# Two fused transformer layers: a new order of four engines, and block-diagonal values written by four strided DMAs

### What is the reference?

```python
# layer 0: x + gate * (softmax-routed mix of 3 experts), with one attention to the context ("prototypes")
# layer 1:
h = ln(x) * (1 + sc_msa) + sh_msa
x = x + self_attn(h) * g_msa            # windows of 64, shifted by 32, 16 heads of 8
h = ln(x) * (1 + sc_mca) + sh_mca
q = (h @ w_q + b_q)                     # 16 heads, D = 8
k, v = split(ctx @ w_kv + b_kv)
scores = q @ k.T / sqrt(8)              # 128 x 120 for each head
top_s, top_i = top_k(scores, 16)
o = softmax(top_s) @ v[top_i]           # done here as a masked softmax over all 120 keys
x = x + (o @ w_co + b_co) * g_mca
x = x + swiglu(ln(x) * (1 + sc_mlp) + sh_mlp) * g_mlp
```

### What does the change do?

Three buffers become two: vcB, its VectorE copy and the semaphore of that copy are gone, and SyncE instead issues four DMAs that write the blocks of `vbdc` from vcM, one for each place n of a head in its group of four, in pieces of D = 8 numbers (32 bytes). They are issued after the window keys and ahead of `x_to_M` and the cross keys. The steps of GpSimd, VectorE, ScalarE and TensorE are put in another order, the product with the values is split from the transposition of the shares, and TensorE gets five matmuls on the identity in each round (fourteen in the second, as before).

```diff
--- before.py
+++ after.py
@@ -97,7 +97,7 @@
         k0T = sb("k0T", C, 2, LC)
         kcT = sb("kcT", C, 2, LC)
         v0 = sb("v0", LC, 2, C)
-        vcA, vcM, vcB = sb("vcA", LC, 2, C), sb("vcM", LC, 2, C), sb("vcB", LC, 2, C)
+        vcA, vcM = sb("vcA", LC, 2, C), sb("vcM", LC, 2, C)
         m0, nm0, l0, r0 = sb("m0", L, 2), sb("nm0", L, 2), sb("l0", L, 2), sb("r0", L, 2)
         P0 = sb("P0", L, 2, LC)
         P0n = sb("P0n", L, 2, LC)
@@ -220,7 +220,7 @@
 
         mv0_ok, m0_ok, nm0_ok, r0_ok, rm_ok, re_ok, rs_ok = sems("mv0_ok m0_ok nm0_ok r0_ok rm_ok re_ok rs_ok")
         rr_ok, pr_ok, dl_ok, x1_ok, mv1_ok, x1w_ok, r1_ok = sems("rr_ok pr_ok dl_ok x1_ok mv1_ok x1w_ok r1_ok")
-        o1T_ok, xA_ok, mv2_ok, vbdc_ok, x3_ok, mv3_ok, x4_ok = sems("o1T_ok xA_ok mv2_ok vbdc_ok x3_ok mv3_ok x4_ok")
+        o1T_ok, xA_ok, mv2_ok, x3_ok, mv3_ok, x4_ok = sems("o1T_ok xA_ok mv2_ok x3_ok mv3_ok x4_ok")
 
         st0_ok, st1_ok, st2_ok, st3_ok, z0_ok, z1_ok, z2_ok = sems("st0_ok st1_ok st2_ok st3_ok z0_ok z1_ok z2_ok")
         z3_ok, t0_ok, t1_ok, t2_ok, lc_ok, rc_ok = sems("z3_ok t0_ok t1_ok t2_ok lc_ok rc_ok")
@@ -355,13 +355,17 @@
 
             def values_to_M(w):
                 sp.wait_ge(vcA_ok, after(w, 1))
-                sp.wait_ge(v_b, after(w - 1, 16))
+                sp.wait_ge(v_b, after(w - 1, 64))
                 sp.dma_start(vcM[:, :, :], vcA[:, :, :]).then_inc(v_m, 16)
 
-            def values_to_B(k):
+            def values_to_blocks(k):
                 sp.wait_ge(v_m, after(k, 16))
-                sp.wait_ge(vbdc_ok, after(k - 1, 1))
-                sp.dma_start(vcB[:, :, :], vcM[:, :, :]).then_inc(v_b, 16)
+                sp.wait_ge(zero_ok, N_ZERO)
+                sp.wait_ge(pe_o2, after(k - 1, 2))
+                for n in range(4):
+                    sp.dma_start(diagonal(vbdc, 0, LC, (32 + D) * n, [[4 * 32, 2 * NG], [1, D]]),
+                                 vcM[:, :, :].rearrange("p b (g j d) -> p (b g) j d", j=4, d=D)[:, :, n, :]) \
+                        .then_inc(v_b, 16)
 
             def x_to_M(w):
                 sp.wait_ge(xA_ok, after(w, 1))
@@ -391,11 +395,10 @@
                         ln_columns()
                         bias_rows()
                         later_weights()
-                if 2 in live:
-                    values_to_B(i2)
                 if 1 in live and i1 > 0:
                     window_keys(i1)
                 if 2 in live:
+                    values_to_blocks(i2)
                     x_to_M(i2)
                 if 1 in live:
                     cross_keys(i1)
@@ -538,14 +541,15 @@
                     normalise(mv2_ok, ln2_ok, z2_ok, xA, mv2, ln2, z2, EPS1, i2)
                 if 3 in live:
                     shift(i3, 1, 3)
+                    keep_top(i3, 1, 2)
                     shift_top(i3, 1)
-                    keep_top(i3, 1, 2)
                     keep_top(i3, 1, 3)
-                    widen(i3, 1)
                     divide(i3, 0)
                 if 1 in live:
                     pool.wait_ge(pe_z1, after(i1 - 1, 1))
                     normalise(mv1_ok, ln1_ok, z1_ok, x1, mv1, ln1, z1, EPS1, i1)
+                if 3 in live:
+                    widen(i3, 1)
                 if 2 in live:
                     shift(i2, 0, 0)
                 if 3 in live:
@@ -749,14 +753,6 @@
                 dve.wait_ge(r1_ok, after(w, 1))
                 v.tensor_tensor(o1T[:, :, :], two(bank(5, C, 0, TP)), r1[:, :, :], ALU.mult).then_inc(o1T_ok, 1)
 
-            def cross_values(j):
-
-                dve.wait_ge(v_b, after(j, 16))
-                dve.wait_ge(pe_o2, after(j - 1, 2))
-                v.tensor_copy(diagonal(vbdc, 0, LC, 0, [[4 * 32, 2 * NG], [32 + D, 4], [1, D]]),
-                              vcB[:, :, :].rearrange("p b (g j d) -> p (b g) j d", j=4, d=D)) \
-                    .then_inc(vbdc_ok, 1)
-
             def x_after_window(w):
                 dve.wait_ge(pe_y1t, after(w, 1))
                 dve.wait_ge(x_m, after(w - 1, 16))
@@ -778,17 +774,17 @@
             def body(i, live):
                 i1, i2, i3 = i - 1, i - 2, i - 3
                 if 2 in live:
-                    window_shift(i2, 2)
                     window_shift(i2, 3)
                 if 3 in live:
                     top16(i3, 1, 1)
+                    if live == range(3, DEPTH):
+                        x_after_swiglu(i3 - 1)
                 if 1 in live:
                     if live == range(2):
                         fold()
                     router_max(i1)
                 if 3 in live:
                     softmax_sum(i3, 0)
-                    cross_values(i3)
                 if 1 in live:
                     router_norm(i1)
                     if live == range(2):
@@ -804,12 +800,11 @@
                     top16(i3, 1, 3)
                 if 1 in live:
                     experts(i1, 0)
-                if 3 in live:
-                    softmax_sum(i3, 1)
-                if 1 in live:
                     experts(i1, 1)
                     residual(i1)
                     stats(x1_ok, st1_ok, mv1_ok, x1, st1, mv1, i1)
+                if 3 in live:
+                    softmax_sum(i3, 1)
                 if 2 in live:
                     top16(i2, 0, 0)
                 if 0 in live:
@@ -836,7 +831,8 @@
                         conditions()
                 if 1 in live:
                     window_shift(i1, 1)
-                if 3 in live:
+                    window_shift(i1, 2)
+                if 3 in live and live != range(2, DEPTH):
                     x_after_swiglu(i3)
 
             iterations(body)
@@ -1112,38 +1108,39 @@
                     pcT_copy(i3, 2)
                 if 1 in live:
                     gate_tanh(i1)
+                if 3 in live:
+                    exps(i3, 1, 2)
                 if 1 in live:
                     z_copy(i1, 0)
                 if 3 in live:
                     pcT_copy(i3, 3)
                 if 1 in live:
                     z_copy(i1, 1)
-                if 3 in live:
-                    exps_top(i3, 1)
-                    exps(i3, 1, 2)
                 if 2 in live:
                     act.wait_ge(modw_ok, after(i2, 1))
                     act.wait_ge(pe_z2, after(i2, 1))
                     modulated(2, h2T_ok, h2T, 5, of_window)
+                if 3 in live:
+                    oc_copy(i3, 0)
+                    exps(i3, 1, 3)
+                if 2 in live:
                     queries_copy(i2)
                 if 3 in live:
-                    exps(i3, 1, 3)
-                    oc_copy(i3, 0)
-                if 3 in live:
+                    exps_top(i3, 1)
                     pcT_copy(i3, 4)
+                if 2 in live:
+                    scores_copy(i2, 0)
+                if 3 in live:
                     pcT_copy(i3, 5)
-                if 2 in live:
-                    scores_copy(i2, 0)
-                if 3 in live:
                     pcT_copy(i3, 6)
                     pcT_copy(i3, 7)
+                if 2 in live:
+                    scores_copy(i2, 1)
                 if 1 in live:
                     act.wait_ge(pe_z1, after(i1, 1))
                     act.wait_ge(pe_v1, after(i1 - 1, 1))
                     act.wait_ge(modi_ok, after(i1, 1))
                     modulated(1, h1T_ok, h1T, 2, of_in)
-                if 2 in live:
-                    scores_copy(i2, 1)
                 if 3 in live:
                     oc_copy(i3, 1)
                 if 2 in live:
@@ -1300,12 +1297,14 @@
             def cross_values(j, b):
 
                 if b == 0:
-                    pe.wait_ge(vbdc_ok, after(j, 1))
+                    pe.wait_ge(v_b, after(j, 64))
                 pe.wait_ge(pcT_ok, after(j, 8, 4 * b + 4))
                 for n in range(4):
                     for gq in range(NG):
                         r = mm(ps[32 * gq:32 * gq + 32, 512 * OC_BANK[b]:512 * OC_BANK[b] + L],
                                vbdc[:, b * NG + gq, n, :], pcT[:, 4 * gq + n, :], n == 0, n == 3)
+
+            def shares_of_cross(j, b):
                 pe.wait_ge(rcw_ok, after(j, 2, b + 1))
                 back_to(bank(OC_BANK[b], C, L, 2 * L), rcw[:, :, :].rearrange("p h d -> p (h d)")).then_inc(pe_o2, 1)
 
@@ -1571,6 +1570,7 @@
                     gate_T(i1)
                 if 3 in live:
                     cross_values(i3, 0)
+                    shares_of_cross(i3, 0)
                 if 2 in live:
                     pe.wait_ge(y1T_ok, after(i2, 2))
                     pe.wait_ge(h2T_ok, after(i2, 2))
@@ -1584,26 +1584,30 @@
                     cross_scores(i2, 2)
                 if 3 in live:
                     probs_T(i3, 6)
+                if 2 in live:
+                    cross_scores(i2, 3)
+                if 3 in live:
                     probs_T(i3, 7)
                 if 1 in live:
                     pe.wait_ge(t2_ok, after(i1, 2, 1))
-                    if live == range(2):
```

(26 more changed lines are left out.)

### What does the profiler show before the change?

How to read it: one execution, slowest core, us unless ns; L and a number is a source line. 1 busy time by engine, 2 the same in 40 slices (tenths; PEclk the granted TensorE clock), 3 DMA queues, 4 the chain that set the end, 5 groups by cost and what they waited for, 6 DMA issues and landing times.

```text
span 510.8 us, 12106 instructions
## 1 busy us (share of the span) xinstructions
PE 426.6 (84%) x3729; PEld 313.0 (61%) x3729; DVE 369.5 (72%) x1976; ACT 338.7 (66%) x801; POOL 268.9 (53%) x436
## 2 busy tenths in 40 slices
PE   6996897898888888989989798988898975876475
PEld 6785573577466746775669466955685554534353
DVE  1222549879897989896979699969796989485800
ACT  2254655577898679966797689767985783456324
POOL 5203115454766376646664577456737674556532
PEclk9699896689999999997899799978997898559559
DMA  8200001010101010101010101010010001000000
GB/s 245 92 0 23 20 1 34 23 28 2 33 22 40 3 31 23 39 2 32 23 28 15 31 11 26 28 31 10 22 44 1 9 23 55 0 2 10 10 2 11
DMA packets 21034, 13.86 MB, mean 27 GB/s; under 512 B 6100, under 2 KB 20490, under 8 KB 20970
## 3 DMA queue, kind: packets, MB, share of 16 engines
q1 hardware_dynamic: 18370, 9.67, 7.1%
q0 software_dynamic: 592, 2.03, 1.2%
q10 hardware_dynamic: 2008, 1.38, 1.0%
HBM read 6.06 MB, written 1.05 MB: 14 GB/s over the span
## 4 chain that ended last, share of the span: by engine, by line
PE 46%; DVE 15%; ACT 15%; issue 13%; POOL 8%; DMA 1%; SPq 1%; POOLq 0%; ACTq 0%; DVEq 0%
PE ps L1216 36%; PE ps L1219 10%; DVE S L664 3%; DVE Sb L671 3%; DVE top L661 2%; ACT u L945 2%; DVE top L667 2%; ACT E_ L911 2%; POOL E_ L472 2%; DVE st L650 1%; POOL ln L445 1%; ACT L1017 1%; POOL z L448 1%; ACT sa L939 1%; DMA rowt<-in_L_xcond_e_b 1%
## 5 line engine op out<-in xcount | busy, mean ns | idle before, releaser
L491 POOL TENSOR_TENSOR E_<-E_,Sb 128x480 f32<-128x480 f32 x64 | 76.8, 1206 | 51.2 <-ACT E_ L911 48.6
L472 POOL TENSOR_TENSOR E_<-S,top 128x480 f32<-128x480 f32 x64 | 63.9, 999 | 31.0 <-DVE top L661 30.6
L661 DVE MAX8 top<-S 128x8 f32<-128x120 f32 x256 | 52.7, 268 | 26.9 <-ACT S L953 26.9
L671 DVE MATCH_REPLACE8 Sb<-top,S 128x120 f32<-128x120 f32 x256 | 65.6, 268 | 0.0
L664 DVE MATCH_REPLACE8 S<-top,S 128x120 f32<-128x120 f32 x256 | 65.6, 268 | 0.0
L1219 PE MATMUL ps<-ident,E_ 128*120 128x128 f32 (+1 forms) x262 | 50.2, 341 | 11.6 <-ACT ocu L920 9.3
L1219 PEld LDWEIGHTS ps<-ident,E_ 128*120 128x120 f32 (+1 forms) x262 | 39.5, 172 | 26.4 <-ACT ocu L920 11.9
L667 DVE MAX8 top<-S 128x8 f32<-128x120 f32 x256 | 53.1, 270 | 0.0
L906 ACT COPY pcT<-ps 120x512 f32<-120x512 f32 x64 | 37.4, 589 | 10.7 <-PE ps L1219 10.6
L953 ACT ACTIVATE S<-ps 128x480 f32<-128x480 f32 x64 | 35.8, 577 | 12.4 <-PE ps L1216 11.7
L1216 PE MATMUL ps<-kbdc,qcT 32*128 32x480 f32 x128 | 42.0, 796 | 1.1 <-ACT qcT L1060 0.7
(11 more groups left out here) (215 smaller groups left out, 1042.9 us busy)
## 6 DMA issues: line engine op xcount, KB each, us to landing
kbdc<-kcT SPq DMA_DIRECT2D x128, 7.5 KB
kbd<-k1T SPq DMA_DIRECT2D x112, 8.0 KB
ew<-in_L_xcond_e_w ACTq DMA_DIRECT2D x1, 1152.0 KB
xM<-xA SPq DMA_DIRECT2D x8, 128.0 KB, 2.1
xB<-xM SPq DMA_DIRECT2D x8, 128.0 KB
c<-in_ctx SPq DMA_DIRECT2D x8, 120.0 KB, 2.2
vcM<-vcA SPq DMA_DIRECT2D x8, 120.0 KB, 2.6
vcB<-vcM SPq DMA_DIRECT2D x8, 120.0 KB, 2.5
```

What stands on the lines that cost most here:

```text
L472: g.tensor_tensor(E_[:, b, h:h + 4, :], S[:, b, h:h + 4, :], top[:, b, h:h + 4, 0:1].to_broadcast([L, 4, LC]), ALU.subtract) \
L491: g.tensor_tensor(E_[:, b, h:h + 4, :], E_[:, b, h:h + 4, :], Sb[:, b, h:h + 4, :], ALU.mult) \
L661: v.max(top[:, b, h, 0:8], S[:, b, h, :]).then_inc(max1_ok, 1)
L671: v.match_replace(Sb[:, b, h, :], top[:, b, h, 8:16], S1[:, h % 4, :], GONE).then_inc(rep2_ok, 1)
```

### How fast was the old version?

| | |
|---|---|
| median of 3 runs | 512.56 us (511.09 to 513.58) |
| the profiled execution | 512.59 us, span 510.8 us |
| busy: PE / DVE / ACT / POOL | 426.6 / 369.5 / 338.7 / 268.9 us |
| mean granted TensorE clock | 0.872 |
| DMA packets | 21034, under 512 B 6100 |
| chain that ended last | PE 46%, DVE 15%, ACT 15%, issue 13%, POOL 8% |

### What did the forecast say?

The prediction took VectorE as nearest to the limit. Terms of 20, 5.7, 5 and 3.5 us made 34 us; about a quarter given back left 26 us, hence 487 us, range 477 to 501.

### Did it help?

The edit saved 2.6% of the run time.

The changed kernel takes 498.88 us (497.04 to 502.13), against 512.95 us for the kernel before, four runs of each: ratio 0.9738, 95% interval 0.9681 to 0.9796. The profiled execution took 498.61 us, its span is 496.8 us. It is faster by 14 us, about half of the 26 us forecast.

The account below looks back on a forecast made before the run.

Parts of the forecast that it names:

- The forecast of h2T: Middle of each round: with h2T put ahead of the exponential of the top scores, ScalarE starts it 1.9 us earlier.
- that of S: First cross scores: with oc copied ahead of the queries, another 1.2 us earlier, about 3 of VectorE's 3.56 us idle.
- the S wait: VectorE's wait for the first cross scores: about 3 us less in each of seven rounds, some 20 us.
- the value copy: VectorE's copy of the values, removed: 0.71 us in each of eight rounds, 5.7 us.
- the window shift: VectorE's third window shift fills idle time before the sum behind the swiglu (L776): 5 us counted of 6.6 left.
- the last top16: Last round: one top16 of 3.5 us moves into VectorE's 5.23 us idle before the sum behind the swiglu (L776).
- a quarter: Deduction from the 34 us sum, because TensorE and ScalarE become the next limits and each round gets five more matmuls.
- The way to the other side: 32-byte pieces hold up the DMA queue, cross keys 5 us late in six rounds, about 530 us; chance of slower 0.07.

### Why the prediction had the direction and the cause, and twice the size

**The main cause.** The kernel is faster because the middle of the round was put in another order: ScalarE starts h2T (the modulated input of cross attention) right behind the transposes of z2 (the normalised input), and not behind a table load and two exponentials, and copies oc (the heads' output) before the queries. VectorE's wait for the first cross scores (S) fell from 26.9 us in 8 waits to 2.6 us. Put alone into the kernel before, with the steps of GpSimd and VectorE that go with it, this order gave 494.4 us against 512.5 (ratio 0.966, 0.959 to 0.973). With ScalarE's order and one swap on GpSimd taken back and the rest of the change kept, the kernel took 537.3 us (ratio 1.053).

**The forecast of h2T was right, that of S a little high.** The prediction said that h2T would come about 1.9 us earlier and the scores another 1.2 us, and that nearly all of a wait of 3.56 us a round would go. After the change h2T starts 0.48 us behind the start of the transposes of z2 (226.53 against 226.05), before it was 2.59 us (282.45 against 279.86): 2.1 us earlier. S then follows h2T by 3.89 us. Before it followed by 5.97 us in the round that the prediction read (288.42 less 282.45), but that round had the clock at its lower level. In an earlier round with the clock at 1.00 (h2T at 178.03) it was 4.60 us, and VectorE waited 2.20 us and not 3.56; these are the two rows of the kernel before:

```profile
182.63 0.57 ACT L953 ACTIVATE S<-ps 128x480 f32<-128x480 f32 x1 [0.41 <-PE ps L1216]
...
183.24 0.84 DVE L661 MAX8 top<-S 128x8 f32<-128x120 f32 x4 [2.20 <-ACT S L953]
```

So the order itself brings S earlier by 2.1 and 0.7 us, 2.8 in place of 3.1, and up to 1.4 us of the wait in the low rounds was the clock's. In the sum this term was nearly right: 20 us were counted for it, and the new middle alone gave 17.5 by the ratio and 18.8 in the profiled execution, counted from the second h2T to the end.

**The step that failed: adding the removed VectorE times.** The sum took 20 us for the S wait, 5.7 for the value copy, 5 for the window shift and 3.5 for the last top16, 34 us in all, as if VectorE set the time wherever it was idle or relieved. Of that it gave back a quarter, 8 us. The last three terms, 14.2 us, gained nothing that the runs show. The premise was weak from the start: in stretches of 44 us the prediction itself has TensorE busy for about 40 us and VectorE for 37, and yet calls VectorE nearest to the limit.

- The value copy shortened no round. With it put back in place of the four DMAs the kernel took 498.85 us, the changed kernel 498.88 (ratios to the kernel before 0.981 and 0.974), and rounds at the upper clock take 49.9 and 49.8 us. VectorE's wait for the router's transposes is 16.3 us with the copy and 21.4 without, so that most of the 5.7 us came back there. The intervals of the ratios overlap, and are too wide to show by themselves that nothing was gained.
- The last top16 was worth nothing: with the end as before, 68.6 us pass from the last h2T to the end, with the move 68.5. The wait it filled fell from 7.3 to 3.8 us, and one in front of a later softmax sum grew from 0.5 to 2.6.
- The window shift shortened no round. Added to the new middle, it gave rounds of 50.4 us against 50.2, and 492.0 us with an interval that overlaps that of the middle alone. The wait that it filled did go (7.2 to 0.7 us between 100 and 420 us), and three waits for TensorE behind it grew by 6.5 us together.
- In the whole change VectorE waits 21.4 us for the router's transposes (12.0 before) and 7.2 for window scores (2.6 before). TensorE limits a part of the round: with 2.6 us a round of expert matmuls left out, the five full rounds fell by 1.1 us each, of which 1.5 us in all were left at the end, at a mean clock of 0.886 in place of 0.907.

**What the prediction left out: where the new TensorE order puts its work.** It gave back 8 us, for TensorE and ScalarE as the next limits and for five more matmuls a round. That TensorE becomes a limit came true. The five matmuls cost nothing that shows: without them the rounds are the same (51.13 and 51.14 us). What costs is where they, the score matmuls and the second value product stand, in front of the transposes of z1 (the normalised input of window attention). With the new middle alone h1T (z1 transposed and modulated) started 7.4 us after h2T; with the new order of TensorE and ScalarE's copies added, 8.7 us. The time went from 494.4 us (ratio 0.966, 0.959 to 0.973) to 501.7 (0.982, 0.974 to 0.990), and the profiled execution from 366.0 to 371.5 us, counted from the second h2T to the end. Without the five matmuls the delay is still 8.4 us. TensorE's waits for h1T grew from 2.0 us to 7.3, as little other work is left behind z1; VectorE's wait in front of x3 (the sum behind cross attention) grew from 0.7 to 6.7; and the chain that ended last went from 45% to 61% TensorE (46% in the kernel before, 62% in the full change). That this delay is where the 5.5 us go is read from the traces, and how the cost splits among the score matmuls, the split value product and ScalarE's copies was not tried.

**How the sum comes out.** Counted from the second h2T to the end, the middle gives 18.8 us where 20 were forecast, the three other terms nothing where 14.2 were, and the TensorE order takes 5.5 where 8 were given back: 13.3 us, and the full change measures 13.2 (384.8 less 371.6). So the runs show no gain from the pieces beside the middle, and with the new middle alone the kernel measured no slower than with the whole change (ratio 0.966 against 0.974; the intervals overlap).

**The clock moved too.** Before, the clock was at its lower level in the middle of three of the five full rounds, behind TensorE's wait for h2T; after, it is at the upper level there and falls for a shorter time elsewhere, in three of four such rounds some 31 us behind h2T. These are the windows rows of the kernel before (230 to 237 us) and then of the kernel after (two stretches); the sixth figure behind the length is the granted clock:

```profile
230.00:237.00 7.00, 6.52 (x26) 3.92 (x24) 3.11 (x17) 3.72 (x8) 4.79 (x10) 0.52 0.20 56
```

```profile
229.00:237.00 8.00, 6.97 (x68) 4.42 (x65) 7.83 (x44) 5.12 (x12) 5.83 (x12) 1.00 0.11 32
258.00:262.00 4.00, 4.00 (x20) 2.95 (x19) 3.97 (x21) 2.98 (x6) 3.23 (x7) 0.57 0.06 12
```

Six score matmul instructions took 1.98 us in the first stretch and take 1.08 after. The low stretch at 258 us costs in its turn: VectorE waits 2.58 us for the router's transposes behind it, and 0.95 in the round without a low stretch. Of the five full rounds of the changed kernel, the one without a low stretch took 49.8 us and the four with one 51.4 to 51.5 us; in the kernel with the new middle and the new TensorE order alone, three without took 49.8 us and two with one 51.5. That is 1.6 us a round, some 6 us in the changed kernel, and the forecast had no term for it. But the kernel before had its low stretches too (52.0 to 53.8 us in its three rounds with one, 50.6 and 52.0 in the two without), so these 6 us are not a loss against it, and do not explain why the gain is 12 us smaller than forecast. No run held the clock fixed, so all of this is read from the rounds and not shown by an experiment. The Trainium skill (TensorE: Matmul & The Clock Gate, What's actually happening) says that the array runs at 1.2 or 2.4 GHz and nothing between. The trace agrees, as the same instructions take 1.98 or 1.08 us. The five matmuls are not what raised the clock in the main: the mean is 0.872 before, 0.903 with the new middle alone, 0.907 in the full change, and 0.898 in that without the five.

**The way to the other side did not occur.** The prediction feared that 3,840 pieces of 32 bytes a round would make the cross keys late. The four DMAs took 0.88 us each to issue, as the old one (0.86), one behind the other, 3.7 us in all, ahead of the cross keys. In the round at 250 us the last DMA of the cross keys is still issued by 266.2 us, 14 us ahead of the score matmuls that read them (21 us in the same round before), and over the whole span TensorE never waited for the cross keys. The queue's share of the engines' time rose from 7.1% to 9.7%.

### What carries over to other kernels?

Price an idle stretch of one engine by what the next engine will then wait for: here 24 us of one wait were removed and 14 us were gained, and three further savings on VectorE, 14.2 us by the forecast, came back as other waits. When an in-order queue is reordered to feed one consumer early, look at what the inserted work now stands in front of; with score matmuls, a value product and five identity matmuls put ahead of the transposes of z1, h1T started 1.3 us later in every full round. And try the pieces of a compound change one at a time: one piece gave ratio 0.966, the whole of it 0.974 (the intervals overlap), and the whole with most of that piece taken back 1.053.

### What did the runs show of the hardware beyond the forecast?

- A VectorE sum of two SBUF tensors got slower when it met a GpSimd instruction. The x1 sum takes 0.42 to 0.43 us in the full rounds of the kernel before, where it runs between GpSimd's maskings, and 1.05 us (once 1.13) after, where it starts inside one that lasts until 230.11 us and ends 0.29 us behind it:

```profile
228.91 1.20 POOL L494 TENSOR_TENSOR E_<-E_,Sb 128x480 f32<-128x480 f32 x1 [0.57 <-ACT E_ L907]
...
229.35 1.05 DVE L710 TENSOR_TENSOR x<-dl,x 128x256 f32<-128x256 f32 x1
```

  The Trainium skill (SBUF — State Buffer, SBUF: two separate sides) says that a VectorE instruction with two SBUF inputs and a GpSimd instruction that reads SBUF take a shared port pair as an exclusive lock, and that the one that comes later is blocked. The trace agrees: the sum starts 0.76 us before the masking ends, and loses 0.63 us in each such round. The same 1.05 us stand in the kernel with the new middle alone, so that one gained in spite of it.
- 32-byte pieces between SBUF buffers were cheap here, though not free. The packets rose by 30,120 for the same bytes (13.86 and 13.87 MB). A DMA of 30 KB in such pieces landed in 2.7 us, where the old one of 120 KB took 2.5, and the queue's share of the engines' time rose from 7.1% of 510.8 us to 9.7% of 496.8, by a third. The Trainium skill (DMA: Bandwidth & Descriptors, Why small descriptors are slow (HBM only)) says that transfers within SBUF don't suffer the penalty of small descriptors. The trace agrees in part: landing is little longer, but the same bytes kept the queue busy for a third more time.
- The same order of ScalarE is worth 17.5 us in one surrounding (with the steps of the other engines that go with it) and some 41 us in another. Without it in the new queue order the rounds take 56.6 us on average, and in three of five of them TensorE has 11 us at a clock of 0.54; that the delay of z1 and the lower clock add up is read from these rounds.
